# Graph attention on one core: filler edges get an index beyond the table, and the gather's bounds check skips them

## The edit

A filler's key gets 15 << 10 = 15,360 in its row field, where it had 0; the table's last row is 12,543. The gather is given a bounds check at that row, with an index beyond it not an error, so that it transfers no row for a filler. What then lies in the slot of `kv` is what was there before, and `kv` is set to zero once, ahead of the first gather, so that this is always a finite number.

```diff
+NO_ROW = 15 << 10
+assert NO_ROW >= NB * P
-FILLER = KEY_BASE - (1 << BLK_SHIFT) + SENT_BIT
+FILLER = KEY_BASE - (1 << BLK_SHIFT) + SENT_BIT + NO_ROW
...
             pool.wait_ge(acc_zero, 1)
-            base = steps[0]
 
             for s in range(2):
                 pool.wait_ge(kv_out[s], 16 * (NB // 2))
+            link(pool.memset(kv_flat, 0.0))
+            base = steps[0]
...
                         pool.indirect_dma_start(kv[:, j, t, :], None, kv_dram,
-                                                bass.IndirectOffsetOnAxis(ap=ring[:, j, R_IDX, t:t + 1], axis=0)
-                                                ).then_inc(gathered[j], 16)
+                                                bass.IndirectOffsetOnAxis(ap=ring[:, j, R_IDX, t:t + 1], axis=0),
+                                                bounds_check=NB * P - 1, oob_is_err=False).then_inc(gathered[j], 16)
```

## The computation

```
q = x[src] @ wq;  k = x[dst] @ wk;  v = x[dst] @ wv          # per edge
att = exp(clip(sum over each head of q * k, -10, 10))         # 400000 x 8
res = segment_sum(att * v, src) / (segment_sum(att, src) + 1e-8) + x
out = layernorm(x + layernorm(res) * ln_scale + ln_bias)      # 12500 x 128
```

## Where the time went without the edit

| | |
|---|---|
| time, median of 3 runs | 5176.15 us (5175.44 to 5176.48) |
| span of the profiled execution | 5176.7 us |
| GpSimd (POOL) busy | 3381.6 us (65%), 3270.6 of it in 3,224 gathers |
| VectorE (DVE) busy | 3795.6 us (73%) |
| first and last gather start | 727.7 and 4992.9 us |
| gathers' DMA queue | 422.78 MB, 29.3% of 16 engines' span |

### Profiler output for the unedited kernel

One profiled execution on the slowest core, in us unless ns is written; L12 is line 12 of the kernel. 1 busy time (PEld: TensorE's weight loads), 2 busy tenths in 40 slices (PEclk: granted clock), 3 DMA queues, 4 the chain that ended last, 5 costly groups with the idle time before them and its releaser, 6 DMA issues.

```text
span 5176.7 us, 88866 instructions
## 1 busy us (share of the span) xinstructions
PE 2983.2 (58%) x17001; PEld 2661.1 (51%) x17002; DVE 3795.6 (73%) x8860; ACT 1637.7 (32%) x4136; POOL 3381.6 (65%) x3288
## 2 busy tenths in 40 slices
PE   0212546666666666666666666666666666666640
PEld 0212335555556655556555555555556565555540
DVE  9999986666666666666666666666666666666668
ACT  7785432222222222222222222222222222222225
POOL 0000027777777777777777777777777777777755
PEclk9556877777777777777777777777777777777755
DMA  0000223333333333333333333333333333333363
GB/s 34 0 0 22 85 68 100 100 99 99 100 99 99 99 100 98 99 99 100 99 100 99 99 99 99 100 99 101 100 101 99 99 99 98 99 100 99 99 68 85
DMA packets 208263, 458.72 MB, mean 89 GB/s; under 512 B 53994, under 2 KB 104678, under 8 KB 208102
## 3 DMA queue, kind: packets, MB, share of 16 engines
q0 software_dynamic: 154752, 422.78, 29.3%
q1 hardware_dynamic: 53478, 35.58, 2.3%
HBM read 438.90 MB, written 19.25 MB: 89 GB/s over the span
## 4 chain that ended last, share of the span: by engine, by line
POOL 24%; issue 24%; DVE 23%; DMA 23%; PE 3%; DVEq 2%; ACT 1%; POOLq 1%; SPq 0%; ACTq 0%
POOL kv L387 24%; DMA kv<-kv_rows,ring 22%; DVE keys L720 5%; DVE keys L721 4%; DVE acc L877 4%; DVE wgt L869 2%; PE psum L642 1%; DVE att L862 1%; DVE att L857 1%; PE psum L652 1%; DVE keys L966 1%; DVE keys L736 1%; DVE keys L737 1%; DVE keys L953 1%; PE psum L586 1%
## 5 line engine op out<-in xcount | busy, mean ns | idle before, releaser
L387 POOL DMA_INDIRECT kv<-kv_rows,ring x3224 | 3270.6, 1014 | 1250.3 <-issue 923.1
L642 PE MATMUL psum<-q_nodes,onehotT 128*128 x6448 | 1276.4, 359 | 1494.9 <-ACT onehotT L507 1490.6
L642 PEld LDWEIGHTS psum<-q_nodes,onehotT 128*128 128x128 f32 x6448 | 1079.1, 253 | 1685.1 <-issue 1685.1
L853 DVE TENSOR_TENSOR prod<-kv,psum 128x512 f32<-128x512 f32 x806 | 553.9, 687 | 1188.1 <-DMA kv<-kv_rows,ring 1131.7
L652 PE MATMUL psum<-wgt,onehot 128*128 128x136 f32 x6448 | 1328.8, 369 | 8.1 <-DVE wgt L869 8.1
L652 PEld LDWEIGHTS psum<-wgt,onehot 128*128 128x128 f32 x6448 | 1197.3, 269 | 9.0 <-DVE wgt L869 9.0
L501 ACT ACTIVATE wgt<-att 128x32 f32<-128x32 f32 x806 | 184.7, 229 | 3169.2 <-DVE att L862 2510.8
L877 DVE TENSOR_TENSOR acc<-acc,psum 128x136 f32 x3224 | 939.8, 291 | 124.7 <-PE psum L652 0.7
L869 DVE TENSOR_TENSOR wgt<-kv,wgt 128x512 f32<-128x512 f32 x806 | 557.5, 692 | 38.4 <-issue 35.1
L844 DVE TENSOR_TENSOR onehot<-iota,ring 128x512 bf16<-128x512 bf16 x806 | 550.8, 684 | 0.0
L857 DVE TENSOR_REDUCE att<-prod 128x32 f32<-128x512 f32 x806 | 546.9, 679 | 0.1
(11 more groups left out here) (101 smaller groups left out, 1015.7 us busy)
## 6 DMA issues: line engine op xcount, KB each, us to landing
kv<-kv_rows,ring POOLq DMA_INDIRECT x3224
kv_rows<-wgt SPq DMA_DIRECT2D x98, 128.0 KB, 1.7
kv<-in_x SPq DMA_DIRECT2D x26, 448.0 KB, 4.2
out<-keys SPq DMA_DIRECT2D x13, 448.0 KB, 3.3
acc<-in_src SPq DMA_DIRECT2D x1, 1562.5 KB, 6.9
acc<-in_dst SPq DMA_DIRECT2D x1, 781.5 KB, 9.9
acc<-in_dst SPq DMA_DIRECT2D x1, 781.0 KB, 8.4
kv<-in_x SPq DMA_DIRECT2D x2, 384.0 KB, 3.7
```

Of the source, the lines that this page charges most:

```text
L387: pool.indirect_dma_start(kv[:, j, t, :], None, kv_dram, bass.IndirectOffsetOnAxis(ap=ring[:, j, R_IDX, t:t + 1], axis=0)).then_inc(gather ...
L642: ins = pe.matmul(bank(2 + j % 2)[:, t * D:(t + 1) * D], onehotT[:, j % 2, t * P:(t + 1) * P], q_nodes[:, bass.ds(at[t], D)], start=True, ...
L853: dve.tensor_tensor(p, kv[:, j % 4, :, 0:D], ps, ALU.mult).then_inc(chain_v, 1)
```

## A guess before measuring

The prediction took GpSimd's issue of gathers, one every 1.321 us, to pace the edge loop. At the loop's end 10.6 us of pace and 9.4 us of lag made 20 us, giving 5156 us, range 5148 to 5255 us.

## Measured

The kernel now needs 0.65% more time.

The changed kernel takes 5211.65 us (5210.10 to 5215.58, 4 runs) against 5176.31 us for the kernel before: a ratio of 1.0065, with a 95% interval of 1.0053 to 1.0077. It is 35 us slower. The profiled execution took 5210.1 us, its span is 5208.3 us.

What follows compares the result with a forecast made beforehand.

Steps and rivals of the forecast that it cites:

- The end of the loop gives 20 us: Last 48 gathers, all reading row 0: back to GpSimd's pace gives 10.6 us, shorter lag of last products 9.4 us.
- If skipped rows cost the queue next to nothing: Condition for the loop's end: the 48 gathers then take 63.4 us, not 74, and the lag falls to 1.9 us.
- the half of the fillers that pad blocks: Fillers spread over the loop, put at 3% of transfers; removing them buys nothing, since the queues have slack.
- the strongest way to the other side: Bounds check lengthens each of 3,224 gathers on GpSimd: 6 ns eats the gain; chance of slower 0.34.
- 30 ns per gather costs 97 us: Slower case: a bounds check adding 30 ns to all 3,224 gathers on the path, giving 5253 us.
- An extra instruction of the sequencer: Bounds check on GpSimd: such an instruction would probably hide behind the running gather; a test per index inside it would not.
- The memset is an estimated 3.4 us: Zeroing kv's 4,096 columns ahead of the first gather: 3.4 us within the wait for the sort, so free.

## Afterwards

### Why the prediction was wrong

The prediction was 5156 us, 20 us faster; the kernel took 5211.65 us, 35 us slower. **Main cause: the bounds check makes GpSimd's preparation of every gather 52 ns longer** (median 946 to 998 ns; the shortest of all 994 ns). 3,224 gathers pace the loop, so this is 168 us. VectorE holding the gathers less gives 113 us of it back, and the skipping about 23 us, which leaves the 32 us between the two profiled spans. With the check alone, no index beyond the table, the kernel took 5234.33 us, 58 us more than without it.

- *The end of the loop gives 20 us: 10.6 us from the pace of the last 48 gathers, 9.4 us from the lag of the last products.* Right in mechanism, and nearly in size. GpSimd's waits between gathers fell by 13.1 us, the lag by 10.1 us, and the changed kernel is 22.7 us faster than the one with the check alone. That reads of one row were the reason is shown too: with many rows named in place of one, and no check, the last 48 gathers took 62.1 us for 73.7 at a DMA share of 0.33 for 0.90, though the whole kernel gained only 13 us by it.
- *If skipped rows cost the queue next to nothing, the kernel gains these 20 us.* The condition held: at the loop's end the DMA share fell to 0.02. The sum built on it is the step that failed: it has no term for the check's own work on GpSimd, and so puts that at 0 ns for each gather. The price isn't set by the skipped rows, 3% of all; it is paid in all 3,224 gathers. (The prediction gives these 3% to the half of the fillers that pad blocks; they are all 12,672 of 412,672. Nothing else hangs on that.) The prediction had named the check as the strongest way to the other side, with 6 ns as the break-even and no row for its size. The measured 52 ns are nearly nine times that.
- *30 ns per gather costs 97 us.* This price for the other side counts every ns of a longer gather in full. By it 52 ns would give 5176 - 20 + 168 = 5324 us; that the measured time still lies in the stated range of 5148 to 5255 us is luck. The gather's mean of 1,014 ns was 946 ns of work and 68 ns, on average, of being held by VectorE, in gathers that start in the first 0.56 us of its weighting or its one-hot comparison. In the changed kernel 33 ns of holding are left, which gives 113 us of the 168 back. So the net cost in the loop was 55 us, less 23 us at the loop's end. That the holding is real time is shown by moving one VectorE operation: with the one-hot comparison away from the weighting, the kernel before took 5075.00 us and the changed one 5134.88 us, 104 and 77 us less, as the excess of the gathers' mean over their median fell by 106 and 74 us. The longer gather is held less often because fewer start in those 0.56 us, 321 for 557 between 1000 and 4800 us; why the beats of the two engines fall so was not isolated.
- *An extra instruction of the sequencer would probably hide behind the running gather.* Right: a MOVE of 29 ns came with each gather, and with the bound loaded once and no MOVE the kernel took 5208.64 us.
- *The memset is an estimated 3.4 us, in the wait for the sort, free.* Right: it took 3.51 us from 703.5 us, and the first gather started at 727.5 us, for 727.7 before.

### What to carry to other kernels

Price an option of an instruction that paces a loop by its count, not by the share of cases that use it: here 12,672 skipped rows saved 23 us, while the check of all rows added 168 us of GpSimd's work and, alone, 58 us to the time. Where padding must read something, let it read many different rows; here that took the slow end away without a check, for 13 us. And look at the median beside the mean of the pacing instruction: here an excess of 68 ns on 946 was another engine's hold, and moving one operation of VectorE was worth 104 us, more than anything in this change.

### What the runs showed of the hardware

The check costs GpSimd 52 ns for a gather of 128 indices (median 946 to 998 ns; 49 to 56 ns by other pairs of the traces), and a gather whose rows are all skipped takes as long to prepare as any, 1.00 us.

At the loop's end, many reads of one 1 KB row of DRAM moved 78 GB/s at a DMA share of 0.90; as many reads of different rows 102 GB/s at 0.33.

A gather that starts in the first 0.56 us of VectorE's weighting or one-hot comparison, both with two SBUF operands and 0.68 us long or a little more, waits until that moment; the products, with one operand in PSUM and 0.69 us long, hold none of the 568 gathers that start while they run. The Trainium skill says in SBUF — State Buffer, section "Who interferes with whom", that a VectorE instruction with two SBUF inputs is in conflict with a GpSimd instruction that reads SBUF, as its second input comes through a read interface that the two engines share. By that rule the two operations and not the products should hold gathers, which read their indices from SBUF, and the traces agree: 3,268 held gathers, all started 0.03 to 0.52 us into one of the two operations. The same section also reports a probe in which a `tensor_tensor` did not stall a DMA, and infers that descriptor generation needs the shared write interface, which that operation doesn't take; here two operations of that kind do hold gathers, and the measurement decides. The page's section "Summary: rules for kernel authors" has the second one to issue fully blocked until the first finishes; here the gather went on 0.12 us ahead of the operation's recorded end, and the measurement decides.
